# The first part of the split row maxima as a one-element maximum, and GpSimd's low parts of w1 and w2 in smaller pieces

### Which function is being tuned?

```python
mod = jax.nn.swish(c) @ w_mod + b_mod
sh_msa, sc_msa, g_msa, sh_mlp, sc_mlp, g_mlp = jnp.split(mod, 6, axis=1)
xn = _ln(x) * (1 + sc_msa[:, None, :]) + sh_msa[:, None, :]
qkv = (xn @ w_qkv + b_qkv).reshape(B, N, 3, NH, HD).transpose(2, 0, 3, 1, 4)
q, k, v = (qkv[0], qkv[1], qkv[2])
q = _ln(q, g_q)
k = _ln(k, g_k)
attn = jax.nn.softmax(jnp.einsum('bhqd,bhkd->bhqk', q, k) * HD ** (-0.5), axis=-1)
o = jnp.einsum('bhqk,bhkd->bhqd', attn, v)
o = o.transpose(0, 2, 1, 3).reshape(B, N, H) @ w_proj + b_proj
x = x + g_msa[:, None, :] * o
xn2 = _ln(x) * (1 + sc_mlp[:, None, :]) + sh_mlp[:, None, :]
h = jax.nn.gelu(xn2 @ w1 + b1, approximate=True)
x = x + g_mlp[:, None, :] * (h @ w2 + b2)
```

### Which lines change?

In `split_max` the copy becomes a maximum over an axis of one element, with the same operands. On GpSimd each of w1's two subtractions of 1152 columns becomes three of 384, and each of w2's three subtractions of 864 columns becomes three of 288; the counts that TensorE and GpSimd wait for go with them.

```diff
@@ mlp_up
-                            pe.wait_ge(w1_lo_done, 3)
+                            pe.wait_ge(w1_lo_done, 7)
@@ mlp_down
-                                pe.wait_ge(w2_lo_done, 3)
+                                pe.wait_ge(w2_lo_done, MT)
@@ split_max
-                    dve.tensor_copy(max_parts[s][:, half, :, :, 0, :], neg_max[s][:, half]).then_inc(max_split, 1)
+                    dve.tensor_reduce(max_parts[s][:, half, :, :, 0, :], neg_max[s][:, half, :, :, :, None], AX.X, ALU.max).then_inc(max_split, 1)
@@ GpSimd
                 for k in range(2):
                     pool.wait_ge(w1_hi_done, k + 1)
-                    low_part(w1_lo[:, k, :], w1_raw[:, k, :], w1_hi[:, k, :], w1_lo_done)
+                    for n in range(3):
+                        cols = slice(n * (MLP // 3), (n + 1) * (MLP // 3))
+                        low_part(w1_lo[:, k, cols], w1_raw[:, k, cols], w1_hi[:, k, cols], w1_lo_done)
                 pool.wait_ge(w1_hi_done, 3)
-                pool.wait_ge(w1_lo_done, 2)
+                pool.wait_ge(w1_lo_done, 6)
                 pool.tensor_tensor(w1_c[LOW, :], w1_raw_c[LOW, :], w1_c[LOW, :].bitcast(F32), ALU.subtract).then_inc(w1_lo_done, 1)
-                pool.wait_ge(w1_lo_done, 3)
-                for n in range(3):
-                    third = slice(3 * n, 3 * (n + 1))
-                    pool.wait_ge(w2_hi_done, n + 1)
-                    low_part(w2_lo[:, third, :], w2_raw[:, third, :], w2_hi[:, third, :], w2_lo_done)
+                pool.wait_ge(w1_lo_done, 7)
+                for m in range(MT):
+                    pool.wait_ge(w2_hi_done, m // 3 + 1)
+                    low_part(w2_lo[:, m, :], w2_raw[:, m, :], w2_hi[:, m, :], w2_lo_done)
```

### What does the profiler show before the change?

The page is one execution under the profiler, slowest core; times in us unless marked ns, Lnnn a source line. Parts: engine busy times, 40 slices in busy tenths (PEclk is TensorE's granted clock), DMA queues, the critical chain, the costliest instruction groups (busy, mean ns, idle before and its releaser), DMA issues.

```text
span 139.3 us, 3115 instructions; the slowest of 8 cores (134.6 to 139.3 us)
## 1 busy us (share of the span) xinstructions
PE 118.7 (85%) x1004; PEld 95.1 (68%) x1004; DVE 82.5 (59%) x195; ACT 74.0 (53%) x125; POOL 49.7 (36%) x67
## 2 busy tenths in 40 slices
PE   3901999897799999997894999999699999999990
PEld 3801899676789866674341376737598999989980
DVE  2139369987889788968799554265632656140023
ACT  2100167038289984565894339776673358535530
POOL 4016039310417007999993000010025082354420
PEclk9995569999999999999997579999999999999999
DMA  1799999200595400000000000000000000020002
GB/s 19 177 192 267 243 204 180 67 5 0 169 362 200 158 16 2 0 2 0 7 0 0 2 5 2 0 0 5 2 2 0 5 0 0 5 85 0 0 0 85
DMA packets 5324, 8.59 MB, mean 62 GB/s; under 512 B 1167, under 2 KB 3515, under 8 KB 5310
## 3 DMA queue, kind: packets, MB, share of 16 engines
q1 hardware_dynamic: 4868, 8.38, 23.2%
q10 hardware_dynamic: 442, 0.03, 0.3%
HBM read 7.79 MB, written 0.59 MB: 60 GB/s over the span
## 4 chain that ended last, share of the span: by engine, by line
PE 69%; DVE 9%; DMA 8%; issue 6%; ACT 4%; DVEq 1%; SPq 1%; ACTq 0%
DMA wm<-in_L_cond_w_mod 8%; PE ps_a L409 6%; PE ps_c L284 4%; PE ps_a L284 4%; PE ps_a L463 3%; PE ps_d L463 3%; DVE max_parts L981 2%; PE ps_b L284 2%; PE ps_b L533 2%; DVE neg_max L966 2%; PE ps_d L533 2%; PE ps_d L540 2%; PE ps_b L534 2%; PE ps_b L540 2%; PE ps_d L511 2%
## 5 line engine op out<-in xcount | busy, mean ns | idle before, releaser
L966 DVE TENSOR_REDUCE neg_max<-ps_a 128x2 f32<-128x512 f32 x32 | 21.4, 687 | 6.2 <-PE ps_a L409 5.4
L1151 POOL TENSOR_TENSOR g_lo<-squares,g_hi 128x256 fp32r<-128x256 f32 x17 | 12.8, 755 | 21.5 <-ACT g_hi L750 21.1
L284 PE MATMUL ps_b<-ident 128*128 128x128 f32 x100 | 16.7, 332 | 2.4 <-POOL ident L1161 2.4
L284 PEld LDWEIGHTS ps_b<-ident 128*128 128x128 f32 x100 | 15.6, 243 | 3.7 <-issue 3.6
L1128 POOL TENSOR_TENSOR rstd<-var_eps,neg_half 128x2 f32<-128x2 f32 x4 | 2.8, 693 | 34.1 <-DVE var_eps L859 34.1
L409 PE MATMUL ps_a<-kT,qT 54*128 54x256 f16 x64 | 12.2, 293 | 2.4 <-DVE neg_max L966 2.2
L1154 POOL TENSOR_TENSOR w_lo<-w_raw,w_hi 128x864 fp32r<-128x864 f32 (+1 forms) x5 | 11.3, 2276 | 0.4 <-POOL wp_c L1205 0.2
L726 ACT ACTIVATE probs<-ps_c,score_scale 128x1024 f32<-128x1024 f32 x8 | 8.9, 1113 | 2.9 <-PE ps_c L449 2.9
L726 ACT ACTIVATE probs<-ps_b,score_scale 128x1024 f32<-128x1024 f32 x8 | 8.9, 1114 | 2.2 <-PE ps_b L449 2.1
L409 PEld LDWEIGHTS ps_a<-kT,qT 54*128 54x128 f16 x64 | 3.9, 97 | 8.6 <-issue 6.7
L284 PE MATMUL ps_c<-ident 128*128 128x128 f32 x48 | 8.5, 300 | 0.0
(11 more groups left out here) (242 smaller groups left out, 332.1 us busy)
## 6 DMA issues: line engine op xcount, KB each, us to landing
wm<-in_L_cond_w_mod SPq DMA_DIRECT2D x1, 1296.0 KB, 18.6
w_raw<-in_L_cond_w SPq DMA_DIRECT2D x1, 1296.0 KB, 10.4
w_raw<-in_L_cond_w SPq DMA_DIRECT2D x1, 1152.0 KB, 7.1
wq_raw<-in_L_cond_w_qkv SPq DMA_DIRECT2D x3, 288.0 KB, 11.0
wm<-in_L_cond_w_mod SPq DMA_DIRECT2D x1, 648.0 KB
res<-in_x SPq DMA_DIRECT2D x2, 288.0 KB, 10.2
gates<-gates_scratch SPq DMA_DIRECT2D x2, 288.0 KB, 3.4
out_x<-gated SPq DMA_DIRECT2D x4, 144.0 KB, 1.8
```

The source lines that it names most:

```text
L284: pe.matmul(dst[:, 0:P], ident[:, :], ident[:, :], start=True, stop=True)
L966: dve.tensor_reduce(neg_max[s][:, quad // 2, qt, parity, j:j + 2], ps_a[:, BANK * parity:BANK * (parity + 1)].rearrange("p (j n) -> p j n" ...
L1151: pool.tensor_tensor(g_lo[s][:, m, :], g_full[:, n % G_BUFS, :], g_hi[s][:, m, :].bitcast(F32), ALU.subtract).then_inc(g_lo_kept, 1)
```

### What were the times without the change?

| what | value |
|---|---|
| time, median of 3 | 142.03 us (142.0 to 147.97) |
| the profiled execution's own time | 140.89 us |
| its span on the slowest core (core 5) | 139.3 us |
| spans of the 8 cores | 134.6 to 139.3 us |
| busy share on core 5: PE, DVE, ACT, POOL | 85%, 59%, 53%, 36% |
| chain that ended last: PE, DVE | 69%, 9% |
| max_parts, line 981, share of that chain | 2% |
| granted TensorE clock on core 5, 64 to 76 us | 0.95, PE busy 8.36 of 12 us |
| granted TensorE clock on core 5, 76 to 83 us | 0.61, PE busy 7.0 of 7 us |
| granted TensorE clock on core 5, 83 to 88 us | 1.00, PE busy 4.93 of 5 us |
| POOL's idle time before line 1128, behind the low parts | 18.9 us |

### Faster or slower?

The edit saved 4.3% of the run time.

The changed kernel is faster. In the runs set against the kernel before, the median went from 142.04 to 137.14 us. Two of the four runs of the changed kernel (138.18 and 142.6 us) count as slow ones, in which one die of the chip or the whole run is some per cent longer, and ratios go by the others. Over these (136.1 and 135.66 us) the ratio is 0.9567, with a 95% interval of 0.953 to 0.9604, or 6.1 us less. The prediction was 3.4 us less.

A forecast was written before the change was run, and what follows sets the result against it. Between 56 and 81 us TensorE was taken as bound by VectorE's row maxima. 142.0 less 2.8 us of copy waits less 0.6 us of clock gave 138.6 us, expected between 136.4 and 140.8.

The forecast's parts named there:

- The excess of the copies is a wait for GpSimd: Split row maxima, 56 to 81 us: VectorE's four copies take 175 to 2082 ns, waiting for GpSimd's instruction in flight.
- Only the copy waits; the subtraction shows no wait: VectorE's split: the same-size subtraction behind the copy takes 157 to 176 ns, so it and the reductions were read as wait-free.
- The pieces cost nothing, and the gain is all the copy's: GpSimd's low parts: ten more instructions, a few tenths of a us each at most, before an 18.9 us wait, cost nothing.
- 2.8 us of waits removed: Two copies on the chain that ended last, 1.10 and 2.08 us, become about 0.18 us each, removing 0.92 and 1.90 us.
- 0.6 us of clock given back: TensorE, 76 to 83 us, granted clock 0.61 after idle time: with the stall gone, some half-speed time returns, 0.6 us.
- ScalarE's exponentials or another core's clock take up half of the gain: Strongest way to the other side: half the gain is lost, time stays about 140.6 us; within 2% was given 0.36.

### Why was the prediction right in direction and wrong in size?

**The main cause.** VectorE splits the row maxima in two operations, a first part (the copy) and a subtraction behind it. A core does this four times, and the second and third split meet GpSimd's long subtractions. Both operations wait for the subtraction that GpSimd has in flight, and the change needs both its parts to be nearly rid of that wait. The one-element maximum does not wait (0.15 to 0.17 us in every trace), which leaves VectorE's subtraction, and with GpSimd's work in pieces that took at most 0.45 us. With the maximum alone the subtraction took over the wait, with 0.81 and 1.65 us in two splits, TensorE's clock still fell to a half, and the time fell by 0.5%. With the pieces alone the copy still took 2.0 to 2.2 us on some cores, and the time rose by 1.5%, of which the traces explain only a part by these copies. With both it fell by 3.0 and 4.3% in two sets of runs.

**The sum of the stage.** The stage is the time from TensorE's first score tile of sequence 0 to its first turn back of that sequence's output; behind it the two kernels take the same time within 0.3 us. On the slowest core of each trace, the copies of the second and third split became shorter by 0.92 us (1.09 to 0.17) and 1.92 us (2.08 to 0.16), and the subtractions behind them longer by 0.27 us (0.17 to 0.44) and 0.23 us (0.16 to 0.39). That is 2.34 us less. The half clock that followed the wait gave back another 1.9 us. This is shown by the kernel before with its slow copies kept and TensorE's waits filled with spare matmuls: its clock stayed up and its stage took 32.55 us, against 34.46 us before and 30.20 us with both parts. The remaining 32.55 - 30.20 is 2.35 us, the sum of the waits. So the whole 34.46 - 30.20 = 4.26 us is explained to within a few hundredths: 55% wait, 45% clock, on the slowest core. The stage before is read from one profile, in which the three slowest cores agree (34.39 to 34.46 us).

Point by point:

- *The excess of the copies is a wait for GpSimd.* Right. On core 5 of the kernel before, the copy that started at 64.24 us ended at 65.33 us and GpSimd's run at 65.30 us; the copy that started at 72.34 us ended at 74.42 us and the run at 74.38 us. GpSimd's two runs there:

```profile
60.10 5.20 POOL L1154 TENSOR_TENSOR w_lo<-w_raw,w_hi 128x1152 fp32r<-128x1152 f32 x2 [0.20 <-POOL wp_c L1205]
...
68.30 6.08 POOL L1154 TENSOR_TENSOR w_lo<-w_raw,w_hi 128x864 fp32r<-128x864 f32 x3 [0.20 <-POOL w_c L1212]
```

  Here the Trainium skill, page "SBUF — State Buffer", section "Who interferes with whom", lists copies and casts that run in a two-port mode, and instructions with two SBUF inputs, as contending with GpSimd, and on trn2 rules it out for reductions. The traces agree on which operations wait: the copy took up to 2.23 us, the subtraction up to 1.67 us, and the one-element maximum 0.16 us amid a GpSimd run. In which mode the copy ran, no run shows.
- *Only the copy waits; the subtraction shows no wait.* This step failed. The subtraction's 157 to 176 ns were measured behind a copy that had already waited until GpSimd was done: in the third split it started at 74.94 us, after GpSimd's last subtraction. It was fast because the copy had paid. With the copy's wait gone and GpSimd's work left whole, the same subtraction took 1.65 us.
- *The pieces cost nothing, and the gain is all the copy's.* The first half held: GpSimd needs 12.7 instead of 11.3 us, with 13.3 us idle behind it. The second half failed: the prediction gave the pieces no term, and what they bring is to VectorE. Without them the time falls by 0.5%, with them by 3.0% in the same set of runs.
- *2.8 us of waits removed.* Nearly right, and partly by luck: 2.84 us went off the copies, less 0.50 us by which the subtractions grew, 2.34 us. The forecast had it from the maximum alone, which made the time only 0.7 us shorter.
- *0.6 us of clock given back.* This term was mis-sized, and is the larger share of the miss: it measured 1.9 us on the slowest core. The granted clock on that core was 0.50 (1.2 GHz) from 75 to 81 us, after TensorE had been nearly idle from 73.2 to 75.2 us, and matmuls that it ran there took longer: a group of eight products of probabilities and v, 0.57 us at full clock in the chain that ended last, took 1.01 us. As an estimate, a row that shows seven busy us at 0.61 has about 5.5 us at half speed in it, and these are worth up to 2.7 us; the forecast could have started from that. On three other cores with the same copies the half clock cost 0.8 us, but the slowest core sets the time.
- *ScalarE's exponentials or another core's clock take up half of the gain* (the way to the other side). They did not: TensorE's wait for the exponentials fell from 0.5 to 0.3 us, and the clock was 1.00 from 64 to 88 us on all eight cores. The 140.6 us given for it is half of the 2.8 us only; half of the whole 3.4 us is 140.3 us.

So the forecast of 3.4 us stands against 4.26 us in the stage: 0.5 us too much for the waits, 1.3 us too little for the clock.

What is open: the first set of runs shows 6.1 us; the stage explains 4.3 us and agrees with the 4.2 us of the second set. The two profiles beside the first set differ by 4.7 us in span, 0.7 of it in the start of the stage. The two sets differ at both ends: the kernel before took 142.0 us in the first and 140.83 us in the second (median of runs from 139.4 to 142.07 us), the changed kernel 135.66 and 136.1 us in the first and 136.22 to 137.3 us in the second. The rest of the 6.1 us stands in no trace, and its cause is not known.

### What carries over to other kernels?

When a short VectorE operation has a long duration, compare its end with the ends of GpSimd's instructions; and before taking the operation behind it as free of the wait, ask whether it only ran after the wait was over. Take the wait away from the whole group: an operation that doesn't contend, and shorter GpSimd instructions for those that do. And price a TensorE wait twice, once for itself and once for the half-clock time that the trace shows behind it, up to where the clock is back and not only to the end of the stage. Filling the waits with spare matmuls gave back the second price alone: 1.9 us of the slowest core's stage.

### What did the runs show that was not expected?

Short GpSimd instructions do not bound a copy's wait by one of them. With the copy kept and GpSimd's pieces of 0.77 us back to back, the copy that met them took 0.48 to 0.88 us on eleven of sixteen cores, and 2.00 to 2.23 us on the other five, on each of these until the end of the whole run. The subtraction was never seen to miss more than the piece it met (0.85 us at most among pieces). All eight cores that met the run about 3.8 us after its start waited for one piece. The other eight, whose clock had fallen before, met it 4.7 to 4.95 us after its start, and five of them waited to its end. What decides among these was not found: two cores of one profile met the run at nearly the same point (4.84 and 4.87 us after its start), and the copy took 2.09 us on one, 0.53 us on the other.

A copy whose source lies in PSUM showed no wait amid GpSimd's run: q's copy at 61.77 us of the kernel before took 0.68 us, as in the changed kernel.
